# A five-stage audio tower on one core: the reciprocal of the softmax sums at another place of VectorE's round, and ScalarE's relus ahead of its taps in the first stage

### What is the reference?

```python
# x: 16 sequences x 256 x 192, f32.  Stage A (token mixing), per sequence:
h = depthwise_conv7(x) + b_dw                  # 7 taps
h = relu(w_pw @ h + b_pw)                      # 192x192
h = maxpool2(h)                                # 256 -> 128 tokens
y = real(fft2(h)); y = layernorm(y)*gamma + beta
# Stage B: one-head attention over 128 tokens.  Stage C ("heads"), per sequence:
q, k, v = split(ln1(layernorm(h)) @ in_w.T + in_b)     # 12 heads of 16
attn = softmax(q @ k.T / sqrt(16))             # 12 x 128 x 128
x = x + (attn @ v) @ out_w.T + out_b
# Stage D/E/F: MLP and 4 experts, a WKV recurrence, a quantized gated MLP
```

### What does the change do?

In ScalarE's list of the first stage the relus (unit t - 2) stand ahead of the taps (unit t) instead of behind them. In VectorE's list of the heads stage the first part's reciprocal stood last but one, for unit t - 2; it now stands behind the aggregate (`c_aggr`), one step later, for unit t - 3. No instruction is added or taken away.

```diff
-            pipelined(act, B // 2, 2, 2, [(a_copy, 3), (a_tap_, 0), (a_relu, 2), (a_last_product, 0)])
+            pipelined(act, B // 2, 2, 2, [(a_copy, 3), (a_relu, 2), (a_tap_, 0), (a_last_product, 0)])
...
             pipelined(dve, B, 2, 3, [(from_second(c_norm_x, 2), 1), (from_second(c_stats, 2), 0), (from_second(c_norm, 2), 1),
-                                     (from_second(c_aggr, 2), 0), (c_cT, 4), (c_add, 5), (only(B - 1, first_x), 4),
+                                     (from_second(c_aggr, 2), 0), (c_recip_first, 3), (c_cT, 4), (c_add, 5), (only(B - 1, first_x), 4),
                                      (c_rowmax_first, 2), (c_recip_second, 3), (c_rowmax_second, 2), (from_second(c_q), 1),
-                                     (c_pT2, 3), (from_second(c_k), 1), (c_recip_first, 2), (c_v, 2)])
+                                     (c_pT2, 3), (from_second(c_k), 1), (c_v, 2)])
```

### Where does the old version spend its time?

One profiled execution on the slowest core, in us unless ns is written; L12 is line 12 of the kernel. 1 busy time (PEld: TensorE's weight loads), 2 busy tenths in 40 slices (PEclk: granted clock), 3 DMA queues, 4 the chain that ended last, 5 costly groups with the idle time before them and its releaser, 6 DMA issues. The chain is left out here.

```text
span 724.4 us, 13548 instructions
## 1 busy us (share of the span) xinstructions
PE 639.8 (88%) x4269; PEld 550.3 (76%) x4278; DVE 497.2 (69%) x1263; ACT 390.9 (54%) x1068; POOL 238.2 (33%) x443
## 2 busy tenths in 40 slices
PE   2888799978988887999999999999999999999544
PEld 2666589967767676899998898898789888998422
DVE  7999556667877775233358134566878689968995
ACT  3554356657867777344353322725582658485643
POOL 0487834647876776144320010001110110101111
PEclk9999989989999999999999999999999999999965
DMA  8500112110010000310000000000000000000000
GB/s 326 211 1 1 29 32 38 31 22 16 15 22 14 14 14 2 77 49 1 1 1 1 0 1 1 1 0 1 1 1 0 23 1 1 2 1 23 1 22 23
DMA packets 30502, 18.51 MB, mean 26 GB/s; under 512 B 23854, under 2 KB 28526, under 8 KB 30062
## 3 DMA queue, kind: packets, MB, share of 16 engines
q1 hardware_dynamic: 30446, 17.80, 8.5%
HBM read 16.22 MB, written 1.57 MB: 25 GB/s over the span
## 5 line engine op out<-in xcount | busy, mean ns | idle before, releaser
L570 PE MATMUL PS<-WD,G 128*128 128x192 f32 x960 | 165.2, 327 | 0.0
L570 PE MATMUL PS<-X,WU 128*128 128x512 f32 (+1 forms) x720 | 153.5, 365 | 3.4 <-ACT G L1119 1.4
L570 PEld LDWEIGHTS PS<-WD,G 128*128 128x128 f32 x960 | 155.6, 190 | 1.0
L1119 ACT ACTIVATE G<-PS,cols 128x512 f32<-128x512 f32 (+1 forms) x144 | 88.2, 616 | 113.7 <-PE PS L570 112.1
L570 PEld LDWEIGHTS PS<-X,WU 128*128 128x128 f32 x720 | 120.2, 188 | 28.1 <-ACT G L1119 4.1
L1089 ACT ACTIVATE E<-PS,nmC 128x128 f32<-128x128 f32 x192 | 66.9, 382 | 4.4 <-DVE nmC L1519 4.4
L2099 POOL TENSOR_TENSOR E<-E,rdC 128x512 f32<-128x512 f32 x48 | 49.7, 1050 | 31.7 <-DVE rdC L1536 24.3
L2184 POOL TENSOR_SCALAR rsF<-rsF 128x1 f32<-128x1 f32 x16 | 4.1, 254 | 144.4 <-ACT q2F L1244 144.4
L1299 DVE SCALAR_TENSOR_TENSOR cv<-x,cols,cv 128x512 f32<-128x512 f32 x80 | 45.5, 641 | 4.2 <-ACT cv L1007 4.2
L1299 DVE SCALAR_TENSOR_TENSOR H<-PS,comb,H 128x192 f32<-128x192 f32 x64 | 23.7, 409 | 31.9 <-PE PS L570 31.5
L1089 ACT ACTIVATION_READ_ACCUMULATOR E<-PS,nmC 128x1 f32 x192 | 43.1, 224 | 0.0
(11 more groups left out here) (263 smaller groups left out, 1378.1 us busy)
## 6 DMA issues: line engine op xcount, KB each, us to landing
raw<-in_w_ffn SPq DMA_DIRECT2D x32, 120.0 KB, 2.6
WD<-in_w_ffn SPq DMA_DIRECT2D x1, 2880.0 KB, 15.3
x<-in_x0b SPq DMA_DIRECT2D x1, 1572.0 KB, 7.1
rows<-in_rows SPq DMA_DIRECT2D x1, 1314.0 KB, 10.9
out<-H SPq DMA_DIRECT2D x3, 384.0 KB, 2.6
MIX<-in_w_in SPq DMA_DIRECT2D x1, 1024.0 KB, 5.3
x<-in_x1b SPq DMA_DIRECT2D x1, 786.0 KB, 8.4
x<-in_x0a SPq DMA_DIRECT2D x1, 524.0 KB, 3.7
```

The lines of the kernel that those rows point to most:

```text
L570: return nc.tensor.matmul(o, l, r, start=start, stop=stop, **kw)
L1119: act.activation(q["G"][:, m, 0:size * T], up_bank(m)[:, 0:size * T], ACT.Gelu, bias=cols[:, HB + w * HCH + m:HB + w * HCH + m + 1]).then_ ...
```

### What were the times without the change?

| what | value |
|---|---|
| median of 3 runs | 725.82 us |
| profiled execution, its own time | 726.14 us |
| its span in the profile | 724.4 us |
| PE (TensorE) busy | 639.8 us, 88% |
| DVE (VectorE) busy | 497.2 us, 69% |
| ACT (ScalarE) busy | 390.9 us, 54% |
| POOL (GpSimd) busy | 238.2 us, 33% |

### What happened to the run time?

The edit saved 1.1% of the run time.

| | before | after |
|---|---|---|
| median | 726.48 us (5 runs, 725.08 to 729.70) | 718.35 us (5 runs, 716.80 to 721.46) |
| ratio after / before | | 0.9887, 95% interval 0.9853 to 0.9922 |
| profiled execution, its own time | 726.14 us | 716.80 us |
| its span | 724.4 us | 714.9 us |
| DVE (VectorE) busy | 497.2 us | 483.4 us |

The two spans differ by more (9.5 us), but 1.7 us of that lies behind the last store's issue.

What follows compares the result with a forecast made beforehand. VectorE was taken to set the first stage's pace, and a loop through VectorE, ScalarE and TensorE the heads stage's: 725.8 + 3.4 (first stage) - 7 (heads stage) = 722.3 us, range 719.0 to 727.5.

Steps and rivals of the forecast that it cites:

- The heads stage is one loop through VectorE, and the normalizations are long while GpSimd scales: Heads stage: 8.1 us per step; normalizations take 0.93 and 0.82 us at the median, 0.37 and 0.32 at best.
- The second normalization's 0.5 us are spent on a later q/k product: Heads stage: 0.5 us freed every step is lost, as TensorE's product starts 3.85 us behind the first normalization, previously 3.76.
- The first normalization gains 0.56 us in nine steps, 5.0 us: Heads stage: with the reciprocal behind the aggregate, the first normalization shortens by 0.56 us in some nine steps.
- the other term: Heads stage: 0.15 us stays gained in each of 14 steps after the second normalization's 0.5 us is spent.
- The first stage loses 3.4 us: First stage: relus delay ScalarE's first tap, VectorE waits about 0.8 us for units 3 to 6; sum about +3.4 us.
- The way to slower: Heads stage: normalizations stay long, later scaling adds 0.45 us in 14 steps, +6 us beside +3.4, 735 us; slower chance 0.14.

### Why was the prediction right or wrong?

What brought the time: 8.1 us (726.48 to 718.35 us) come from moving the reciprocal in VectorE's list of the heads stage; with that move alone the kernel took 718.56 us against 726.85, with the relus' move alone 727.14, which is no difference beyond the interval. The cause is that VectorE's two normalizations, whose operands all lie in SBUF, no longer have to stand still while GpSimd scales the exponentials. Above all the first one: in the kernel before it took 0.93 us or more in 9 of the 14 steps, up to 1.27, instead of 0.37. Once the stage had filled, steps with a long one lasted 8.4 to 9.0 us and those with a short one 7.8 to 8.1 us. After the change every step of the settled loop lasts 7.6 to 7.7 us.

Step by step:

- **The heads stage is one loop through VectorE, and the normalizations are long while GpSimd scales: right.** With VectorE's list left as it was, and only GpSimd's scaling held back behind the normalizations, they took 0.37 and 0.30 us and the kernel 722.3 us, about half of the gain; the reciprocal then waited up to 0.27 us for ScalarE in each step. With the reciprocal also put behind the copy of v, where it does not wait, the kernel took 718.9 us. With the changed kernel and one superfluous 0.7 us instruction put into GpSimd's idle time, the second normalization grew from 0.30 us to 0.48 to 0.57 us in the settled steps and the kernel to 722.1 us; 2.5 us of that growth lie in the heads stage, and the rest is not accounted for.
- **The second normalization's 0.5 us are spent on a later q/k product: right.** The product starts 3.75 to 3.85 us behind the first normalization, as forecast, against 3.76 in the step of the kernel before that the forecast used. With the reciprocal at the very front of the step, which in the loop only exchanges it with the copy of v, the second stayed at 0.83 us and the first took 0.33 in 10 of 14 steps: the kernel took 717.6 us, the whole gain.
- **The first normalization gains 0.56 us in nine steps, 5.0 us: this term was mis-sized.** It was built from the median (0.93 us). The sum over the steps fell from 12.0 to 5.4 us, 6.6 us, because four of them took 1.19 to 1.27 us. A median hides the tail of a distribution with two or three levels; the sum (or the mean) is what a loop pays. With the 0.15 us per step of the other term, 2.1 us, this would have given 8.7 us; the stage gained 141.5 - 133.1 = 8.4 us, where 7 were forecast. In the twelve settled steps the loop became 7.0 us shorter (99.2 to 92.2 us) and the first normalizations 5.2 us, which leaves 0.15 us a step for the other term. That holds for the sum only: the steps with a short one lost 0.1 to 0.4 us, those with one of 1.26 or 1.27 us 1.1 to 1.3 us.
- **The first stage loses 3.4 us: wrong in size, the larger miss.** This was 0.8 us of wait for each of four units, added in full. The stall behind the tap came (0.65 us idle at each of the four), but a step in the middle of the stage grew by only 0.40 us (from 55.18 - 46.30 = 8.88 to 56.58 - 47.30 = 9.28 us). The failing assumption was that a wait of VectorE adds to the rest unchanged. While VectorE waits, GpSimd does one of its own instructions on SBUF, and the ten taps that follow overlap with less of its work: they took 5.72 us instead of 6.04. The next fences show it, first the kernel before, then the changed one. In all, the last pooling came 1.6 us later counted from the first, and of that 0.5 us were left at the start of the heads stage, behind a stretch in which the granted clock was lower in the kernel before (0.86 against 0.98 from 80 to 92 us). The kernel with the relus moved alone was 0.3 us slower by the medians, with an interval from 1.8 us faster to 1.2 us slower: no loss that can be measured.
- **The way to slower** (long normalizations stay, and the later scaling is added) did not come: in no kernel was a normalization that began 0.14 us or more ahead of the pair of scalings held by the pair; at 0.11 us or less it came out either way.

A gain of 3.5 us was forecast and 8.1 us were measured. In the two traces 2.9 us of this miss of 4.6 us are loss that did not reach the heads stage (3.4 forecast, 0.5 found), and 1.4 us are gain of the heads stage that was left out; the last 0.3 us are within the scatter of the runs. The forecast's own terms, 2.1 and 5.0 us against 3.4 us, give 722.1 and not 722.3 us, which changes nothing.

```profile
37.45 6.02 DVE L1299 SCALAR_TENSOR_TENSOR cv<-x,cols,cv 128x512 f32<-128x512 f32 x10
37.51 1.11 POOL L2027 TENSOR_TENSOR yn<-yn,rows 128x192 f32<-128x192 f32 x1
38.70 0.66 POOL L2030 TENSOR_TENSOR H<-yn,rows 128x192 f32<-128x192 f32 x1
```
```profile
37.43 0.59 POOL L2027 TENSOR_TENSOR yn<-yn,rows 128x192 f32<-128x192 f32 x1
38.01 5.72 DVE L1299 SCALAR_TENSOR_TENSOR cv<-x,cols,cv 128x512 f32<-128x512 f32 x10 [0.65 <-ACT cv L1007]
38.11 1.10 POOL L2030 TENSOR_TENSOR H<-yn,rows 128x192 f32<-128x192 f32 x1
```
Two GpSimd instructions ran beside the taps before (1.11 and 0.66 us), one does after (1.10), and the other takes 0.59 us, all within VectorE's wait. In the kernel before, ten taps with neither of the two beside them (at 29.17 us) took 5.35 us. That this is where the 0.3 us of the taps come from is read from the traces; no run took GpSimd's work away to test it.

Of two engines excluding each other the Trainium skill, "SBUF — State Buffer", section "Who interferes with whom", says that VectorE and GpSimd share a pair of SBUF ports, that VectorE's `tensor_scalar` between SBUF operands can use both of its ports, and that whichever instruction is issued first keeps the pair to its end, while the other is blocked and not slowed. By that rule the trace agrees: a normalization that starts at 231.38, while a scaling runs until about 232.22, ends at 232.35. Which of the two was issued first the recorded starts do not tell: the normalization at 239.79, recorded 0.11 us ahead of the scaling, was the one that stood still.

### What carries over to other kernels?

When the same VectorE instruction has two or three durations in one trace, lay its long instances beside GpSimd's timeline: if they end 0.1 us behind the end of a GpSimd instruction, as all the long ones did here, the cost is an exclusion, and the cure is to change what releases GpSimd (here an 0.2 us reciprocal), not the instruction. Sum such durations over the loop instead of taking the median, and keep the short instruction on the critical loop ahead of the long ones of GpSimd. A recorded lead of 0.14 us or more over the scaling was enough here, one of 0.11 us was not always. A new wait on one of the two engines can cost less than its length (here 0.40 us of 0.65), where the other uses the time for work that would have collided later; that this is the reason was argued from the traces.

### What did the runs show of the hardware that was not expected?

- Who comes first is decided by very little, and does not follow from the recorded starts. In the kernel before, the first normalization starts 0.11 us ahead of GpSimd's scaling in the step at 223.27 and in the step at 239.79; GpSimd's preceding instruction (0.70 us) started 0.55 us ahead of it in both and is still running. It took 0.37 us the first time, and 1.27 us the second.
- The pattern repeats between executions: in the kernel before and in the one with only the relus moved, the first normalization's 14 durations are the same within 0.02 us except the last (1.19 and 0.93 us): 0.93, 0.93, 0.74, three short ones, 1.27 and so on. So this is no noise between runs; what selects the level in a step stays open.
- A hold-up shows as duration, not as idle time: VectorE's busy time fell by 13.8 us with the same instructions, so a busy share of 69% had 14 us of standing still in it.
